# One bias addition per chunk on GpSimd, behind the four norms

## The diff under test

The biased rows of a chunk are written by one operation over four blocks (512 columns), with the bias read again for every block, where there were four operations of 128 columns. In the main loop it stands behind the chunk's four norms; before, each block's addition stood behind that block's norm, so that three of the four additions came ahead of the last norm.

```diff
@@ with_bias(c), the first two chunks
-                for u in range(CU):
-                    i = nc.gpsimd.tensor_tensor(X[:, CU * c + u, :], XC[c % 3][:, u, :], tgbo[:, :], ALU.add)
-                i.then_inc(xb_ok, 1)
+                biased(c)
+
+            def biased(c):
+
+                nc.gpsimd.tensor_tensor(X[:, CU * c:CU * c + CU, :], XC[c % 3][:, :, :],
+                                        tgbo[:, :].rearrange("p (u d) -> p u d", u=1).to_broadcast([P, CU, D]),
+                                        ALU.add).then_inc(xb_ok, 1)
@@ norm(c), the other fourteen
                 for u in range(CU):
                     i = nc.gpsimd.tensor_scalar(xn[:, u, :], XC[c % 3][:, u, :], nmean[:, u:u + 1], rstd[:, u:u + 1],
                                                 ALU.add, ALU.mult)
-                    if u == CU - 1:
-                        i.then_inc(xn_ok, 1)
-                    i = nc.gpsimd.tensor_tensor(X[:, CU * c + u, :], XC[c % 3][:, u, :], tgbo[:, :], ALU.add)
-                i.then_inc(xb_ok, 1)
+                i.then_inc(xn_ok, 1)
+                biased(c)
```

## The program it belongs to

```python
x = x + tanh(g_xattn) * xattn(layernorm(x), ctx, ctx)     # softmax(q k^T / sqrt(8)) v, then W_o and b_o
x = x + tanh(g_ffn) * ffn(layernorm(x))
# ffn: gates = softmax(x w_red wg_n^T); expert = argmax(gates)
#      o = (gelu(x W1[e] + b1[e]) W2[e] + b2[e]) * max(gates)
```

## The kernel as it stood

| | |
|---|---|
| time, median of 3 runs | 364.43 us (362.58 to 365.57) |
| profiled execution | 361.82 us, its span 358.9 us |
| TensorE busy | 310.4 us (86%) |
| VectorE busy | 286.3 us (80%) |
| GpSimd busy | 258.4 us (72%) |
| ScalarE busy | 241.2 us (67%) |
| mean granted TensorE clock | 0.972 |

### Profiler output for the unedited kernel

The page is one execution under the profiler, slowest core; times in us unless marked ns, Lnnn a source line. Parts: engine busy times, 40 slices in busy tenths (PEclk is TensorE's granted clock), DMA queues, the critical chain, the costliest instruction groups (busy, mean ns, idle before and its releaser), DMA issues.

```text
span 358.9 us, 15463 instructions
## 1 busy us (share of the span) xinstructions
PE 310.4 (86%) x5630; PEld 234.1 (65%) x5630; DVE 286.3 (80%) x1031; ACT 241.2 (67%) x604; POOL 258.4 (72%) x413
## 2 busy tenths in 40 slices
PE   3978999999999899999998976777788999999940
PEld 1625666775776576676775654656666999999830
DVE  7787989989899899989999999887677666666610
ACT  3666799898888888988978964656333555555410
POOL 6585755376467898889889667785777777777771
PEclk9989999999999999999999999898999999999995
DMA  5345534523422423323211121251224543333110
GB/s 117 97 145 144 117 112 136 132 87 90 118 72 87 153 66 120 111 67 115 86 43 64 58 74 46 85 140 44 63 78 131 145 122 106 114 104 101 59 41 0
DMA packets 47157, 34.01 MB, mean 95 GB/s; under 512 B 9800, under 2 KB 42955, under 8 KB 47083
## 3 DMA queue, kind: packets, MB, share of 16 engines
q1 hardware_dynamic: 42440, 23.90, 24.0%
q0 software_dynamic: 4352, 9.00, 7.4%
q10 hardware_dynamic: 292, 0.13, 0.1%
HBM read 17.13 MB, written 10.04 MB: 76 GB/s over the span
## 4 chain that ended last, share of the span: by engine, by line
PE 57%; DVE 19%; issue 8%; ACT 6%; POOL 3%; SPq 2%; DMA 1%; POOLq 0%; DVEq 0%; ACTq 0%
PE m L1343 9%; PE sc L1315 8%; PE pv L1252 6%; PE sc L1177 6%; DVE mx L1035 5%; PE pv L1264 4%; PE m L1407 4%; PE m L1400 4%; PE sc L1187 3%; PE sc L1170 3%; POOL out L502 2%; PE m L1276 2%; DVE TV L1044 2%; PE m L1340 2%; PE sc L1303 2%
## 5 line engine op out<-in xcount | busy, mean ns | idle before, releaser
L1035 DVE TENSOR_REDUCE mx<-sc 128x8 f32<-128x512 f32 x128 | 82.2, 684 | 14.4 <-PE sc L1187 14.1
L502 POOL DMA_INDIRECT out<-fo,rr x71 | 70.0, 986 | 23.9 <-issue 19.1
L429 POOL DMA_INDIRECT records<-XR,pos x64 | 63.4, 991 | 17.3 <-issue 16.6
L626 ACT ACTIVATE PT<-sc 128x512 f32<-128x512 f32 x64 | 38.1, 595 | 21.4 <-issue 15.2
L1343 PE MATMUL m<-w,fgT 128*128 x280 | 49.8, 301 | 0.1
L1315 PE MATMUL sc<-fxT,w1s 128*128 128x128 f32 x276 | 43.6, 281 | 4.9 <-DVE w1s L1006 2.9
L1014 DVE SCALAR_TENSOR_TENSOR fo<-m,rr 128x128 f32<-128x128 f32 x70 | 24.5, 350 | 27.8 <-PE m L1343 27.6
L1252 PE MATMUL pv<-PT,V 128*32 128x64 f32 x2048 | 42.7, 224 | 3.0 <-DVE NV L1055 2.6
L1315 PEld LDWEIGHTS sc<-fxT,w1s 128*128 128x128 f32 x276 | 36.9, 194 | 7.0 <-ACT fxT L609 3.4
L1177 PE MATMUL sc<-Qd,kT 32*128 32x128 f32 x1024 | 40.1, 273 | 0.0
L609 ACT ACTIVATE fxT<-sc 128x128 f32<-128x128 f32 x69 | 19.1, 277 | 31.2 <-PE sc L1303 31.2
(11 more groups left out here) (224 smaller groups left out, 728.0 us busy)
## 6 DMA issues: line engine op xcount, KB each, us to landing
rr<-records SPq DMA_DIRECT2D x71, 72.0 KB, 2.1
XC<-in_x SPq DMA_DIRECT2D x16, 256.0 KB, 4.3
C<-in_ctx SPq DMA_DIRECT2D x16, 256.0 KB, 3.1
Qd<-Qf SPq DMA_DIRECT2D x64, 64.0 KB, 1.9
Kd<-kb SPq DMA_DIRECT2D x64, 32.0 KB
w<-in_L_ffn_W SPq DMA_DIRECT2D x16, 128.0 KB, 3.1
out<-fo,rr POOLq DMA_INDIRECT x71, 2.3
w1l<-in_L_ffn_W SPq DMA_DIRECT2D x8, 128.0 KB, 3.9
```

The source lines that it names most:

```text
L429: nc.gpsimd.indirect_dma_start(out=records, out_offset=bass.IndirectOffsetOnAxis(ap=pos[:, u:u + 1], axis=0), in_=XR[:, u, :], in_offset=N ...
L502: nc.gpsimd.indirect_dma_start(out=out_rows, out_offset=bass.IndirectOffsetOnAxis(ap=rr[q][:, R_ID:R_ID + 1].bitcast(U32), axis=0), in_=fo ...
L626: nc.scalar.activation(pt[:, 0:2], sc[:, 0:2, 256:512], ACT.Exp)
L1035: nc.vector.tensor_reduce(mx[c % 2][:, t:t + 2, HI * u:HI * u + HI], sc[:, t:t + 2, 0:256].rearrange("p t (i k) -> p t i k", i=HI), AX_X, ...
```

## On the chip

The edit cost 0.83% of the run time.

| | before | after |
|---|---|---|
| time, median of 34 runs each | 363.25 us (359.3 to 366.66) | 365.9 us (362.01 to 368.26) |
| ratio of the times | | 1.0083, 95% interval 1.006 to 1.0106 |
| span of the profiled execution | 358.9 us | 365.6 us |
| GpSimd busy | 258.4 us | 250.8 us |
| VectorE busy | 286.3 us | 289.8 us |

The kernel became slower by 0.83%, some 3.0 us (0.0083 x 363.25). The ratio leaves out slow runs, more than 1.5% above the fastest of their kernel, so it is not the quotient of the two medians (1.0073).

A forecast was written before the change was run, and what follows sets the result against it. The prediction took TensorE to bound the kernel where the change acts, VectorE and ScalarE behind it. About 8 us freed on GpSimd would mostly become idle time, gaining 0 to 0.5 us of 364.4: 364.0 us, range 361.6 to 366.4.

The forecast's parts named there:

- GpSimd is freed of about half a microsecond a chunk: Bias add on GpSimd: one 1.28 us add replaces four taking 1.80 us, freeing 0.52 us a chunk, about 8 us.
- Nobody waits for that half microsecond: Norms end 3.3 us before TensorE turns the chunk; GpSimd idles before the masked copy, so 0.5 us mostly becomes idle time.
- the sum is 0 to 0.5 us faster: Whole kernel: 0 to 0.5 us of 364.4 gained, at most some tenths from record rows sent sooner.
- The strongest way to be slower: The 1.28 us add holds memory against VectorE's reductions: 0.25 us a chunk, 4 us, 368.4 us; slower by over 1%: 0.07.
- The rival: At the start, from the follow-ups: new order makes TensorE's granted clock fall for longer; ratio 1.006 to 1.010, no chance given.

The follow-up runs named there:

- run with four adds in a row: Against the kernel before: the main loop's four bias additions stay four operations of 128 columns but stand behind the chunk's four norms; ratio 1.004, median 365.24 us.

## Review

### Why the prediction was wrong

The change made the kernel slower, 365.9 us against 363.25 us, ratio 1.0083 (1.006 to 1.0106). The prediction was no change with a slight lean to faster, 364.0 us, 361.6 to 366.4. The time lies in that range, which is 4.8 us wide, but it moved the other way; that it lies there is no merit of the mechanism.

**The main cause.** VectorE stood still behind GpSimd. With the change, GpSimd's operations of a chunk come in one long stretch: four norms, the add of 1.27 us, and in the fourth chunk a row of fills of constants directly behind. VectorE's five small operations that split a bias run in that place, on the way to the maxima that ScalarE and TensorE need next. In the kernel before they were over at 37.16 us and the fills began at 37.90; with the change the add held one of them until the fills had begun, and the cast behind it then stood until the fills were over. With the change in the first four chunks alone two of the five lasted 1.20 and 1.75 us, where the kernel before had 0.38 and 0.40 us, and TensorE then waited 1.71 us for ScalarE, once: between two of its matmuls 5.00 us passed instead of 3.44, with the granted clock the same 0.91 in both. With the whole change it was 5.09 us. When these five operations were moved to a slot in which GpSimd is idle, those two matmuls lay 3.22 us apart, and the whole change had a ratio of 1.0019 (0.9984 to 1.0054) instead of 1.0083. The same move in the kernel before gave 0.9984, so by the ratios some 1.7 of the 3.0 us went with the collision (1.0083 less 1.0035, of 363 us) and 1.3 stayed. The intervals are some 0.36% to either side, so this division is rough. Compared at like clock (with a straight line through span against mean clock, some 1.8 us for each 0.01, taken out), the change cost an estimated 2.9 us without the move and 0.9 us (0.5 to 1.4) with it in both kernels, so some 2 us went. In the traces the stretch between the two matmuls was 1.6 us longer.

**What stayed** is some 0.9 us, and where it arises is argued from the trace and not settled. Two of the routing's products on VectorE lasted 0.92 and 1.35 us beside the add, with the bias split moved or not; single ones of their kind took 0.18 to 0.52 us before. The change in the last twelve chunks alone, which has these two stalls, took 1.0027 (0.9985 to 1.0069) of the time before, too near to 1 for the ratio to show them; at like clock its spans are 0.8 us longer (0.3 to 1.2). No run took these two stalls away by themselves.

**Step by step:**

- *GpSimd is freed of about half a microsecond a chunk.* Right: 1,268 ns for the add against 1,277 ns predicted from the shape alike, and 258.4 us busy became 250.8.
- *Nobody waits for that half microsecond.* Right: the norms end 5.5 us ahead of TensorE's transposes in the trace after, and GpSimd waited longer for ScalarE before the masked copy (27.6 us became 40.1).
- *So the sum is 0 to 0.5 us faster.* This step failed. It counted who waits for GpSimd's results by semaphores, and put at nothing what GpSimd's operations do to VectorE's while both are at work: two operations of the bias split stood for 2.95 us together, and the kernel was some 3 us slower. The kernel before shows that price in its own timeline: an operation of 0.17 us lasts 0.38 to 0.41 us beside a GpSimd operation of 0.47 us and ends together with it.
- *The strongest way to be slower: the long add holds VectorE's reductions, 0.25 us in every chunk, 4 us in all.* Near, but of the wrong operations and in the wrong places. The reductions read PSUM and took 684 ns in the mean before and after. Hit were small operations that read SBUF, few of them, each by up to 1.6 us.

The Trainium skill, in "SBUF — State Buffer", section "Who interferes with whom", says that a VectorE instruction with two SBUF inputs contends with a GpSimd instruction that reads SBUF, that copies and casts can contend as well, in modes that use two ports, and that `tensor_reduce` never does on trn2. The trace agrees in what was hit: the two-input products (1.20 and 1.35 us), the cast (1.75 us), and not the reductions (684 ns). By this rule such meetings were to be expected from the form of the operations alone; the trace does not show which mode the cast ran in.

**The rival.** TensorE's granted clock fell to its lower level, 1.2 GHz, in every profiled execution's start, from 19.8 to 36.9 us in that of after, and only from 21.3 to 24.7 us in that of before; from 10 to 20 us TensorE had been busy for 7.58 and 8.22 us. These two executions differ by 6.7 us, more than twice the measured loss; at 1.8 us for each 0.01 of mean clock, as the spans of the runs have it, their clocks of 0.956 and 0.972 make up some 2.9 us of that, an estimate. Why the clock stayed low for longer in that execution is not shown. It does not carry the loss: the median clock was 0.965 after and 0.966 to 0.969 in executions of before, and among executions of the same clock, 0.967 to 0.970, the spans were 363.5 us after and 360.0 us before. These executions of the two kernels are from different series, but the change in the first four chunks, beside the kernel before in one series, cost 1.4 us (1.0 to 1.9) at like clock too.

### What to carry to other kernels

Before GpSimd operations are merged or put behind one another, look in the timeline at what VectorE runs at those times: its two-input operations and casts on SBUF may get through only where a GpSimd operation ends, and not at every such place, so an order that looks wasteful can leave more openings. Fewer and longer operations on an engine that nobody waits for can so cost time on an engine that sets the end. And where executions of one kernel spread by 2%, compare the places where two traces part at the same granted clock before a cause is read from the whole difference, and compare spans at like clock.

### What the runs showed of the hardware that had not been expected

- VectorE's wait could outlast a single GpSimd operation. With four adds of 0.45 us in a row a product of VectorE lasted 1.33 us, over three of them, and a cast lasted 1.75 us beside GpSimd fills of 0.11 to 0.54 us each that followed one another without idle time. But in the same run with four adds in a row three small operations (0.37 to 0.38 us) and another product (0.53 us) got in where one add ended and the next began; and in the kernel before, where norms and adds alternate without idle time, the five of the bias split got in at each change (0.37 to 0.41 us). The Trainium skill, in "SBUF — State Buffer", section "SBUF: two separate sides", says that whichever of the two starts first holds the shared pair of ports for its whole instruction; the run with four adds in a row shows one wait that went on over the two instructions after, and there the measurement decides. What decides at which end of an operation VectorE gets in was not tried.
- The spans of one kernel spread by some 5 us with the clock: the 12 executions of the kernel before, run again, went from 358.6 us at a mean clock of 0.978 to 363.4 us at 0.951.
